# First attention stage of a two-layer tower: backward convolution as products on the tensor engine

### What does this kernel compute?

```python
h = take(tok_w, ids)                          # (8, 512, 128)
x = layernorm(h)
xz = x @ in_proj_w.T                          # 128 -> 512
x_proj, z = xz[..., :256], xz[..., 256:]
# depthwise causal convolution, 7 taps, then a 256x256 projection and silu
seq_mixer = lambda v, cw, cb, pw, pb: silu((conv7(v, cw) + cb) @ pw.T + pb)
y_fwd = shift_right(seq_mixer(x_proj, conv_fwd_w, ..., proj_fwd_w, ...))
y_bwd = flip(shift_right(seq_mixer(flip(x_proj), conv_bwd_w, ..., proj_bwd_w, ...)))
y = (y_fwd + y_bwd + x_proj * diag_weight) * silu(z) * gate_scale
out = layernorm(x + y @ out_proj_w.T) * ln_g + ln_b
h = h + out
```

### Which lines change?

All slabs are written out, with three buffers for the tokens, projections and gates. The backward convolution, its projection and the x half of the in-projection are multiplied ahead of the loop into seven 128x256 weights (`back_w`); each slab's backward branch is then seven accumulated products of the shifted tokens for each half. The forward convolution stays on DVE, but its first tap is done by ACT, which also scales the tokens. POOL no longer adds products; it adds `ln_b` to h and makes both norms' small steps. The second norm of slab s-1 is done between the convolutions of slab s+1. The core of the diff (`mark`/`need` as before, `gated` has the same three operations as before, `last_moments` and `residual` those of the second norm, with the last addition folded in):

```diff
+            k["xz_nat"] = sb0("xz_nat", [P, 4, D])
...
+            def first_moments(s):
...
+            def conv(s, g):
+                dve.wait_ge(first_tap, HB * s + g + 1)
+                out = conved[s % 2][:, g, :]
+                for t in range(1, TAPS):
+                    ins = nc.vector.scalar_tensor_tensor(out, xp[s % 3][:, g, span(0, t)], k["tap"][:, 0, g, t:t + 1],
+                                                         out, ALU.mult, ALU.add)
+                    if t < TAPS - 1:
+                        st.need(st.mark(ins))
+                    else:
+                        ins.then_inc(fwd_ready, 1)
+            def gated(s, g):
...
+            def last_moments(s):
...
+            def residual(s):
...
+            for s in range(3):
+                first_moments(s)
+            dve.wait_ge(edges, 14)
+            for g in range(HB):
+                conv(0, g)
+            for s in range(NSEQ):
+                if s + 1 < NSEQ:
+                    conv(s + 1, 0)
+                if s:
+                    last_moments(s - 1)
+                if s + 1 < NSEQ:
+                    conv(s + 1, 1)
+                if s:
+                    residual(s - 1)
+                for g in range(HB):
+                    gated(s, g)
+                if s + 3 < NSEQ:
+                    first_moments(s + 3)
+            last_moments(NSEQ - 1)
+            residual(NSEQ - 1)
...
+            def bias(s):
+                pool.wait_ge(xn_ready, s + 1)
+                nc.gpsimd.tensor_tensor(slab(s), slab(s), k["ln_b"][:].unsqueeze(1).broadcast_to([P, NT, D]),
+                                        ALU.add).then_inc(biased, 1)
...
+            for s in range(NSEQ):
+                if s:
+                    norm2(s - 1)
+                bias(s)
+                if s + 3 < NSEQ:
+                    norm(s + 3)
+            norm2(NSEQ - 1)
...
+            def back_weights():
+                for t in range(TAPS):
+                    pe.wait_ge(scaled_ready, t + 1)
+                    for c in range(HB):
+                        last = nc.tensor.matmul(bank[t // 2][:, DI * (t % 2):DI * (t % 2 + 1)], k["xz_nat"][:, c, :],
+                                                scaled[t % 2][:, c, :], start=(c == 0), stop=(c == HB - 1))
+                    last.then_inc(back_ready, 1)
+            def forward(s):
+                pe.wait_ge(silu_ready, 4 * s - 2) if s else pe.wait_ge(back_used, BACK_TURNS)
+                for g in range(HB):
+                    pe.wait_ge(fwd_ready, HB * (s + 1))
+                    for c in range(HB):
+                        last = nc.tensor.matmul(bank[g][:], k["proj_w"][:, 0, c, P * g:P * (g + 1)],
+                                                conved[s % 2][:, c, :], start=(c == 0), stop=(c == HB - 1))
+                    last.then_inc(proj_ready, 1)
+            def backward(s, g):
+                if s:
+                    pe.wait_ge(silu_ready, 4 * (s - 1) + 3 + g)
+                pe.wait_ge(front_used, FRONT * s + 1)
+                for t in range(TAPS):
+                    last = nc.tensor.matmul(bank[2 + g][:], back_w[:, t, P * g:P * (g + 1)], xf[s % 3][:, span(1, t)],
+                                            start=(t == 0), stop=(t == TAPS - 1))
...
+            for s in range(2):
+                tokens(s)
+                products(s)
+            back_weights()
+            for s in range(NSEQ):
+                forward(s)
+                if s + 2 < NSEQ:
+                    tokens(s + 2)
+                for g in range(HB):
+                    backward(s, g)
+                if s + 2 < NSEQ:
+                    products(s + 2)
+                output(s)
...
+            def scale(s):
+                act.wait_ge(nmr_ready, s + 1)
+                if s >= 2:
+                    act.wait_ge(front_ready, FRONT * (s - 2) + 1)
+                for j in range(NT):
+                    last = nc.scalar.activation(xn[s % 2][:, j, :], h[:, NT * s + j, :], ACT.Identity,
+                                                scale=rstd1[:, j:j + 1], bias=nmr[:, j:j + 1])
...
+            def front(s):
+                if s >= 3:
+                    act.wait_ge(y_ready, HB * (s - 2))
                 for g in range(HB):
-                    nc.scalar.activation(xp[u][:, g, PAD:PAD + T], take(s, 1 + g), ACT.Copy).then_inc(front_used, 1)
-
-            def front_z(s, u):
+                    nc.scalar.activation(xp[s % 3][:, g, PAD:PAD + T], take(s, 1 + g), ACT.Copy).then_inc(front_used, 1)
                 for g in range(HB):
-                    nc.scalar.activation(gate[u][:, g, :], take(s, 3 + g), ACT.Silu).then_inc(front_used, 1)
...
+                    nc.scalar.activation(gate[s % 3][:, g, :], take(s, 3 + g), ACT.Silu).then_inc(front_used, 1)
+                for g in range(HB):
+                    act.wait_ge(front_used, FRONT * s + 2 + g)
+                    nc.scalar.activation(conved[s % 2][:, g, :], xp[s % 3][:, g, span(0, 0)], ACT.Copy,
+                                         scale=k["tap"][:, 0, g, 0:1]).then_inc(first_tap, 1)
...
+                for t in range(TAPS):
+                    if t >= 2:
+                        act.wait_ge(back_ready, t - 1)
+                    for c in range(HB):
+                        last = nc.scalar.activation(scaled[t % 2][:, c, :], k["proj_w"][:, 1, c, :], ACT.Copy,
+                                                    scale=k["tap"][:, 1, c, t:t + 1])
+                    last.then_inc(scaled_ready, 1)
+                for n in range(BACK_TURNS):
+                    store(n)
...
+            for s in range(2):
+                scale(s)
+                front_tokens(s)
+                front(s)
+            back_weights()
+            scale(2)
+            for s in range(NSEQ):
+                for g in range(HB):
+                    silu(s, 0, g)
+                if s + 2 < NSEQ:
+                    front_tokens(s + 2)
+                for g in range(HB):
+                    silu(s, 1, g)
+                if s + 2 < NSEQ:
+                    front(s + 2)
+                if s + 3 < NSEQ:
+                    scale(s + 3)
```

More of the change, by code:

```diff
@@ L63, in slabs, with __init__, mark, need @@
     step(NSEQ - 1, 1, 0)
+class Marks:
+    def __init__(self, eng, sem):
+        self.eng, self.sem, self.n = eng, sem, 0
+    def mark(self, ins):
+        ins.then_inc(self.sem, 1)
+        self.n += 1
+        return self.n
+    def need(self, n):
+        self.eng.wait_ge(self.sem, n)
 class Steps:
@@ L418, in attention0 @@
         sb, pb, sem = parts(nc, ctx, "a_")
[L419 to L425, removed]
+        stats1 = sb("stats", [P, NT, 6])
+        mv1 = sb("mv", [P, NT, 2])
+        negm = sb("negm", [P, NT])
+        var1 = sb("var", [P, NT])
+        rstd1 = sb("rstd", [P, NT])
+        nmr = sb("nmr", [P, NT])
+        stats2 = sb("stats2", [P, NT, 6])
+        mv2 = sb("mv2", [P, NT, 2])
+        var2 = sb("var2", [P, NT])
+        rstd2 = sb("rstd2", [P, NT])
+        xn = [sb(f"xn{i}", [P, NT, D]) for i in range(2)]
+        xf = [sb(f"xf{i}", [P, XW]) for i in range(3)]
+        xp = [sb(f"xp{i}", [P, HB, XW]) for i in range(3)]
+        gate = [sb(f"gate{i}", [P, HB, T]) for i in range(3)]
+        conved = [sb(f"conved{i}", [P, HB, T]) for i in range(2)]
+        scaled = [sb(f"scaled{i}", [P, HB, DI]) for i in range(2)]
+        back_w = sb("back_w", [P, TAPS, DI])
         mix = sb("mix", [P, 4, T])
-        gate = [sb(f"gate{u}", [P, HB, T]) for u in range(2)]
         both = sb("both", [P, HB, T])
@@ L431, in attention0 @@
         nrm_g = sb("nrm_g", [P, NT, D])
-        nrm_b = sb("nrm_b", [P, NT, D])
         bank = [pb(f"bank{i}") for i in range(8)]
         edges = sem("edges")
-        var_ready, var_eps, rstd_ready = sem("var"), sem("eps"), sem("rstd")
-        var2_ready, var2_eps, rstd2_ready = sem("var2"), sem("eps2"), sem("rstd2")
+        moments, var_eps, rstd_ready, nmr_ready = sem("moments"), sem("eps"), sem("rstd"), sem("nmr")
+        moments2, var2_eps, rstd2_ready = sem("moments2"), sem("eps2"), sem("rstd2")
         xn_ready, front_ready, front_used = sem("xn"), sem("front"), sem("front_used")
-        prod_ready, sum_ready, fwd_ready = sem("prod"), sem("sum"), sem("fwd")
+        scaled_ready, back_ready, back_used = sem("scaled"), sem("back"), sem("back_used")
+        first_tap, fwd_ready = sem("first_tap"), sem("fwd")
         proj_ready, silu_ready = sem("proj"), sem("silu")
-        y_ready, out_ready, out_used = sem("y"), sem("out"), sem("out_used")
+        y_ready, out_ready, out_used, biased = sem("y"), sem("out"), sem("out_used"), sem("biased")
         dve_step = sem("dve")
@@ L455, in span, with slab @@
             return slice(at, at + T)
+        def slab(s):
+            return h[:, NT * s:NT * (s + 1), :]
         @block.sync
@@ L470, in _ @@
         def _(dve):
[L471 to L475, removed]
+            for i in range(3):
```

(199 more changed lines are left out.)

30 lines of the change are left out of this document (7 added, 23 removed).

### Where does the old version spend its time?

The page is one execution under the profiler, slowest core; times in us unless marked ns, Lnnn a source line. Parts: engine busy times, 40 slices in busy tenths (PEclk is TensorE's granted clock), DMA queues, the critical chain, the costliest instruction groups (busy, mean ns, idle before and its releaser), DMA issues. The chain is left out here.

```text
span 1203.4 us, 16723 instructions
## 1 busy us (share of the span) xinstructions
PE 757.0 (63%) x4231; PEld 609.8 (51%) x4231; DVE 879.7 (73%) x1918; ACT 485.4 (40%) x1170; POOL 656.4 (55%) x657
## 2 busy tenths in 40 slices
PE   2623455554448994366878787878788857079920
PEld 2211233332448993235665756565657646079920
DVE  0799999998753555769989888988898567336642
ACT  2234444432116663434444444545454211057720
POOL 6666655555255045744656464646474323773775
PEclk9767777777658997577979797978797975579965
DMA  5183000000013235000000000000000000144642
GB/s 96 35 257 72 0 0 0 0 0 1 0 34 97 74 92 118 15 1 1 1 1 1 1 0 0 0 1 0 0 0 1 1 0 12 52 132 140 164 117 74
DMA packets 85289, 47.91 MB, mean 40 GB/s; under 512 B 23028, under 2 KB 80632, under 8 KB 85240
## 3 DMA queue, kind: packets, MB, share of 16 engines
q1 hardware_dynamic: 60216, 24.55, 8.0%
q0 software_dynamic: 7168, 14.69, 4.4%
q10 hardware_dynamic: 17856, 8.13, 2.3%
HBM read 25.72 MB, written 21.63 MB: 39 GB/s over the span
## 5 line engine op out<-in xcount | busy, mean ns | idle before, releaser
L1602 DVE COPY s_we<-experts 128x642 f32 (+1 forms) x124 | 77.7, 628 | 61.4 <-DVE s_ys L1610 50.1
L1772 ACT ACTIVATE s_hid<-s_bank,s_we 128x128 f32<-128x128 f32 x340 | 101.2, 366 | 38.3 <-PE s_bank L1745 33.3
L504 DVE SCALAR_TENSOR_TENSOR a_conved<-a_xp,tap,a_conved 128x512 f32<-128x512 f32 x108 | 108.2, 1002 | 4.0
L579 POOL TENSOR_TENSOR a_conved<-a_conved,a_prod 128x512 f32<-128x512 f32 x70 | 107.4, 1535 | 6.1
L635 PE MATMUL a_bank<-out_w,a_y 128*128 128x128 f32 x128 | 31.7, 396 | 125.2 <-DVE a_y L543 125.2
L1745 PE MATMUL s_bank<-s_xt,s_we 128*128 128x128 f32 x680 | 102.0, 286 | 0.6 <-issue 0.4
L1734 PE MATMUL s_bank<-s_we,s_hid 128*128 128x128 f32 x680 | 98.9, 280 | 0.6 <-ACT s_hid L1772 0.6
L635 PEld LDWEIGHTS a_bank<-out_w,a_y 128*128 128x128 f32 x128 | 27.8, 301 | 131.8 <-DVE a_y L543 114.3
L1745 PEld LDWEIGHTS s_bank<-s_xt,s_we 128*128 128x128 f32 x680 | 88.8, 198 | 3.1 <-issue 2.4
L1734 PEld LDWEIGHTS s_bank<-s_we,s_hid 128*128 128x128 f32 x680 | 86.6, 194 | 2.2 <-ACT s_hid L1772 1.0
L1642 POOL DMA_INDIRECT rows_in<-s_xn_all,s_pos x64 | 63.2, 987 | 37.3 <-issue 19.2
(11 more groups left out here) (237 smaller groups left out, 2206.5 us busy)
## 6 DMA issues: line engine op xcount, KB each, us to landing
s_xs<-rows_in SPq DMA_DIRECT2D x124, 64.0 KB
rows_out<-s_ys ACTq DMA_DIRECT2D x124, 64.0 KB, 2.1
rows_in<-zeros SPq DMA_DIRECT2D x1, 4992.0 KB, 20.2
experts<-in_L_ffn_W SPq DMA_DIRECT2D x1, 2048.0 KB, 10.6
experts<-in_L_ffn_W SPq DMA_DIRECT2D x4, 512.0 KB, 6.2
out<-h SPq DMA_DIRECT2D x8, 256.0 KB, 2.3
experts<-in_L_ffn_b SPq DMA_DIRECT2D x8, 128.0 KB, 4.3
experts<-in_L_ffn_w SPq DMA_DIRECT2D x1, 1024.0 KB, 6.1
```

The source lines that it names most:

```text
L504: ins = nc.vector.scalar_tensor_tensor(out, xp[u][:, g, span(d, t)], w, out, ALU.mult, ALU.add)
L579: nc.gpsimd.tensor_tensor(out, first, prod[n % RING][:], ALU.add).then_inc(sum_ready, 1)
L1602: nc.vector.tensor_copy(we[u][:], k[f"experts{n}"][:, bass.ds(e, 1), :].rearrange("p a c -> p (a c)")).then_inc(w_copied, 1)
L1772: last = nc.scalar.activation(hid[v][:, g, :], bank[2 + v % 2][:, P * g:P * (g + 1)], func, bias=we[v][:, B1.start + g:B1.start + g + 1])
```

### What were the times without the change?

| what | value |
|---|---|
| time, median of 3 runs | 1210.3 us (1207.59 to 1212.7) |
| span of the profiled execution | 1203.4 us |
| PE busy over the span | 757.0 us (63%) |
| DVE busy over the span | 879.7 us (73%) |
| POOL busy over the span | 656.4 us (55%) |
| ACT busy over the span | 485.4 us (40%) |

### What was predicted before the run?

PE was to bound the stage: 35 us ahead of the loop, six slabs at 24.5 and two at 23 (193 us), a 5 us tail; ending near 262 instead of 312.5 us, 50 us sooner, gives 1160 us, range 1144 to 1184.

### Did it help?

Faster: a run takes 5.3% less time than it did.

The changed kernel takes 1145.5 us (median of 4 runs, 1145.0 to 1146.1) against 1210.2 us before (1207.6 to 1212.7): a ratio of 0.947 with a 95% interval of 0.945 to 0.949. It is 64.8 us faster.

A forecast was written before the change was run, and what follows sets the result against it.

The forecast's parts named there:

- the token scaling: On DVE in the stage's loop: scaling the tokens, counted as 5.2 us a slab that DVE gives up.
- DVE set the pace before and was to need about 20 us a slab afterwards: In the stage's loop: DVE, busy 32.4 of 34 us before, was estimated to need about 20 us a slab after.
- The clock should hold: PE's clock in the stage: expected to stay at 1.00, as seen before with PE busy 30 of 30 us.
- The rival: PE's gaps keep its clock low: slab about 46 us, kernel near 1310 us; chance 0.04 of over 0.5% slower.
- PE was to need 24.5 us a slab: In the stage's loop: PE's products, output, transposes and waits were put at 24.5 us a slab, bound by PE.
- The products: On PE, per slab: four forward, fourteen backward and four first products, 22 x 0.88 = 19.4 us.
- Output and transposes: On PE, per slab: counted by a quarter of a pass for each 128 columns, about 3.5 us.
- The 1.5 us for waits between engines: On PE, per slab: an allowance of perhaps 1.5 us for waits between engines.
- Ahead of the loop: From the stage's start: fronts of two slabs and folding of the weights, estimated at about 35 us.
- the 20 us of DVE's work for slab 0: Ahead of the loop: DVE's backward convolution for slab 0, put at 20 us, was to go away.
- The two slabs without a next front: Two of the loop's slabs, without a next slab's transposes and first products, were put at 23 us each.
- The tail behind the last output product: At the end of the stage: a tail of 5 us after the slabs.

The follow-up runs named there:

- run 753: Not a run's number: 753 ns per 128x512 multiply-add, in the kernel before with POOL's backward-convolution additions cut from 512 to 8 columns; 1129.1 us.

### Why was the prediction right, and 15 us too cautious?

The forecast was 1160 us (1144 to 1184); measured were 1145.5 us, at the lower end. The direction and the mechanism held; the size of PE's slab was off, and so were two smaller readings: what the token scaling costs DVE, and what went away ahead of the loop.

- **The main cause.** In the kernel before, DVE set the pace of the stage, and POOL's additions held DVE up. The change takes these additions away and gives the work to PE, and a slab falls from 33.8 to 22.1 us. With POOL's additions of the backward convolution cut to 8 columns, and all instructions and their order kept, the kernel before went from 1206.9 to 1129.1 us, and a slab from 33.8 to 22.4 us. In the kernel before a 128x512 multiply-add took 1080 ns on average, in that run 753; the four token scalings of a slab 5.18 us, in that run 1.11. Eight additions a slab whose sum nothing reads, put on POOL beside the changed kernel, cost 33 us (1178.8 against 1145.5). The Trainium skill, "SBUF — State Buffer", section "Who interferes with whom", says that a DVE instruction with two SBUF inputs contends with a GpSimd instruction that reads SBUF. The multiply-adds, which read two tiles, agree: 1080 against 753 ns. The token scaling reads one tile and lost more; by what path is not shown here.
- **DVE set the pace before and was to need about 20 us a slab afterwards: right.** DVE was busy for 32.4 of 34 us before, and for 19.1 us of a slab of 22.1 in the changed kernel. The forecast listed the token scaling as 5.2 us given up; its own work is only 1.1 us, the rest was time lost to POOL.
- **The clock should hold: right.** The granted clock was 1.00 in every steady stretch, with PE busy 23.0 of 23 us. The rival, PE held at the lower level by its gaps, did not come, as there were no gaps: in the loop PE waited for the gate only in the last two slabs, 6.5 us in all.
- **PE was to need 24.5 us a slab: the step that missed.** It was 22.08. The products took 18.9 us instead of 19.4. Output and transposes took 3.2 instead of 3.5, a sum that comes out with two records for each transpose where the trace has one. The 1.5 us for waits between engines were not there at all. The order hides them: PE makes the next slab's first products (3.4 us) while ACT and DVE finish the gate. With these products put behind the output the kernel took 1184.6 us, 39 us more, since in a slab PE then waited 4.0 us for the gate and DVE about 9 us for the first tap. The prediction did not read the order; it put a flat allowance in its place. Over six slabs the term is 14.5 us, nearly all of the 16 us by which the stage ended sooner than forecast.
- **The rest of the sum.** Ahead of the loop 34.4 us (forecast 35), a size that came out with a wrong reading beside it: the 20 us of DVE's work for slab 0 that were to go away are its forward and backward convolution together (four chains of about 5.2 us, 37.9 to 58.5 us in the trace), and only the backward half, about 10 us, went. The two slabs without a next front took about 23 us each, as forecast, though no working was given for the 23; each holds a wait of 3.3 us for the gate, and the clock fell in them (0.93 and 0.90). The tail behind the last output product took 4.1 us (forecast 5). The stage ends at 246.2 us against a forecast of 262.
- **What carries how much.** The backward branch as PE products alone, put into the kernel before with its loop and order kept, gave 1174.3 us: half of the gain. The other half is the order that keeps PE fed. In that run a slab was 5.8 us longer than in the changed kernel, and PE's waits for the gate (3.0 us) and the tokens (0.7) and its slower output and transposes (1.8) make up 5.5 of them. That the second norm is lagged gave nothing: with it done at once the kernel took 1147.3 us, the same within the intervals. PE's products are what bounds the stage now: with three of seven backward products it took 1119.0 us, and DVE, 2 us a slab behind, set the pace. The token scaling and the first taps moved to ACT were not tried alone.

### What carries over to other kernels?

When an engine is busy all the time, ask first whether its operations take longer than they do elsewhere in the same trace: here the same multiply-adds took 8.4 and 4.7 us in one slab, and the third of each slab that was lost to a neighbour was worth 78 us. Work given to POOL is not free just because POOL has idle time: each 128x512 addition cost DVE 0.95 us in the kernel before (11.4 us for twelve). The Trainium skill, "Perfetto Trace Analysis", section "Optimizing Scalar/DVE Operations", warns that moving work between these two might not help as they share a read port. Here that split is what made DVE 11.4 us a slab slower. When work goes to PE, put PE's independent products between what it hands out and what it waits for, and follow the chain through all engines: with the next slab's first products behind the output product instead of ahead of it, the same instructions took 39 us more.

### What did the runs show of the hardware?

- Small DVE operations lost most beside POOL's additions: four 128x128 multiply-adds went from 1.14 to 5.40 us, so that each took nearly as long as one addition (1.35 against 1.47 us), while six 128x512 ones went from 4.7 to 8.4 us. POOL's 128x4 steps cost DVE nothing: six multiply-adds beside them took 4.69 us, as with POOL idle. POOL paid instead: its step with the power took 1.46 us beside these multiply-adds, and 1.02 in the kernel before where none ran.
- A wait of PE cost more than its own time. With the next slab's first products behind the output PE stood idle for 4.0 us before the output product; the granted clock was 1.00 in the backward products before it and 0.50, the lower level, in the output product, which took 5.25 us (168.85 to 174.10) against 2.74 us in the changed kernel, where PE had not been idle and the clock was 1.00. With only the backward branch made into PE products in the kernel before, PE had been idle for 3.0 us, and the clock of the output and transposes was 0.66. The stretch of the output product in the run with the first products behind it, then in the changed kernel (columns: length, busy PE, PEld, DVE, ACT, POOL, clock, DMA share, GB/s):

```profile
169.00:174.00 5.00, 5.00 (x24) 5.00 (x25) 1.03 (x8) 0.00 (x0) 1.42 (x3) 0.50 0.00 0
```

```profile
170.60:173.40 2.80, 2.80 (x25) 2.78 (x25) 2.50 (x11) 1.82 (x3) 1.34 (x2) 1.00 0.00 0
```
